# Attention's normalisation moved to ScalarE, and the first layer routed as one group

## The chip, the cores and the metric

The kernel runs on one core of one Trainium2 chip. Its time is the device time of one execution in microseconds; the median of three runs stands for the kernel. A profiled execution has a time of its own, and a span, which reaches from the first to the last instruction of the trace.

The core's engines run side by side, each through its own program in order, and wait for one another at semaphores: TensorE (PE; its weight loads are PEld), VectorE (DVE), ScalarE (ACT), GpSimd (POOL) and SyncE (SP), which issues most of the transfers.

## The reference, cut to what matters

The input is 4096 tokens of 128 numbers in float32. Three layers follow each other: a mixture of experts, an attention, and the same mixture again. LN below has no weights.

```
def moe(y):                               # applied to LN(x)
    n = LN(y) * ln_gamma + ln_beta
    p = softmax(n @ router_w.T)           # 8 experts
    gates = softmax(top2(p));  comb = gates at the two experts, 0 elsewhere
    out = sum_e comb[:, e] * swiglu(n, gate_up_w[e], down_w[e])      # hidden width 384
    return out + swiglu(n, shared_gate_up_w, shared_down_w)              # hidden width 128

def attn(y):                              # applied to LN(x), in windows of 128 tokens
    q, k, v = y @ Wq.T + bq, y @ Wk.T + bk, y @ Wv.T + bv
    s = q @ k.T / sqrt(128);  s = s where it is among its row's 32 largest, else -inf
    o = softmax(s) @ v
    r = leaky_relu(o, 0.01) + y
    return (r - mean(r)) / sqrt(var(r) + eps) * gamma + beta

x = x + 0.5 * moe(LN(x));   x = x + attn(LN(x));   x = x + 0.5 * moe(LN(x))
```

## The kernel before, in words

**Steps and turns.** The tokens are 32 tiles of 128. Four tiles make a step, so each layer has eight steps. The residual `xres` stays on chip. In each mixture a step's rows are normalised, their two experts are picked, and every row is written twice into a buffer in memory, to a place in the region of each of its experts (POOL, `scatter`, one indirect transfer for each tile and choice, L1726). When a list of blocks has been made, the experts work through it. A block is 128 rows of one region: SP loads the rows and the expert's gate and up weights, TensorE turns the rows round (L793) and multiplies them (L800 gate, L809 up, L820 down, 6 products each), ScalarE scales and shifts the turned rows (L1049), takes SiLU (L1052) and copies the result (L1058), VectorE multiplies gate and up (L1543), and POOL writes the result back to memory at the rows' own places (`slot`, L1747). Twelve buffers hold rows and results of blocks, so the load of block B waits for the store of block B - 12.

**Groups and lists.** The steps of a layer are cut into groups. A group has a region of its own for each expert, and each region is filled up to whole blocks, for which a group has seven blocks more than its rows need. `GROUPS = ((3, 5), (8,))`: the first layer has one group of three steps and one of five, 31 and 47 blocks, the second has one of eight, 71. `LISTS` says after which steps a list is made: the last list of a group has all blocks that are left, an earlier one only as many as must be full by then (eight for each step, less seven). A group's last list waits for all its rows to be in memory and for the filling of its regions. `LEVELS` orders the blocks of a last list so that the results of the first steps are complete first: the results of step J are loaded when the blocks up to its level are stored. The list is made by a chain of short VectorE instructions (`block_list`, L1361 to L1428), four of which (L1411 to L1416) go over blocks times bins.

**Turns.** Attention goes by ten turns. Turn s searches the 32 largest scores of step s (VectorE, L1515 and L1520, 32 places in which other work is put by `between`), finishes attention of step s - 1, routes step s - 2 of the second layer, and prepares step s + 1: ScalarE scales the two results of each row by their gates (`gate_rows`, L956), VectorE adds them (`combine`, L1457), and ScalarE normalises (`norm_x`, L964). The exponentials (`exps`, L1030) are ScalarE's last work in a turn, the probabilities and their reciprocal (L1530, L1534) come behind the search on VectorE. The part of a turn that finishes attention is: `leaky`, the statistics of r (`stats_after`), the square root's iteration (`norms_after`), then `scaled` for each of four tiles (L1485, subtract the mean, multiply by gamma), `attended` for each (L1494, multiply by the root and add to the residual), all at places of the search; and `biased` on POOL (L1737), which adds beta to the residual when the step has been normalised. The next turn's `stats_route` waits for `attended`.

**Order.** Each engine's program is an order of its own, written out by hand and by a planner. `WEAVE` gives the planner's part: for each engine a string of counts, and at each call of `turn()` the engine does so many parts of blocks ("z5" is five zeros). On TensorE a block has four parts (turn, gate, up, down), on SP two (rows, weights), on ScalarE three, on VectorE and POOL one. The first attention turn stands in TensorE's program behind 165 parts, some 41 blocks.

**The end.** After the last turn the gates of the second layer are worked out, the results of seven steps are loaded into four buffers, scaled by ScalarE (56 instructions L956) and added by VectorE, and the last step is joined in halves (`last_joins`, L1461) and put out.

## Time and profile before

| | us |
|---|---|
| median of three runs | 546.54 (544.11 to 551.48) |
| the profiled execution, its own time | 548.3 |
| its span | 546.5 |
| TensorE busy | 468.9 (86%), mean granted clock 0.974 |
| VectorE busy | 368.8 (67%) |
| ScalarE busy | 348.1 (64%) |
| POOL busy | 288.6 (53%) |

A share of the whole span says little here, since the stages differ: VectorE is busy about half the time up to 270 us and nearly all of it from there to 440 us. So the profile is read by stretches: the busy time of each engine in a stretch, the count of blocks begun in it, then the instructions of one engine in order of time, with what ended the idle time before each. The clock is a share of the full 2.4 GHz.

### The profile page before, as it was taken

To read this page: it belongs to the slowest core of one execution; us is meant where nothing else is said; L and a number is where in the kernel's file an instruction comes from. 1 tells how busy PE (TensorE), PEld (TensorE's weight loads), DVE (VectorE), ACT (ScalarE), POOL (GpSimd) and SP (SyncE) were. 2 spreads that over 40 slices of the span, in tenths; PEclk is the share of its full clock that TensorE was granted. 3 is DMA by queue.
4 is the path that set the end of the run, shared out by engine and by line. 5 is a ranking of instruction groups with operands and counts; after the bars stand their busy time and mean duration, and the time that the engine had idled before them with its cause. 6 is when DMAs were issued, how large, how long until landed. Compare 5 with 4: busy or idle time off the path is not lost.

```text
span 546.5 us, 13689 instructions
## 1 busy us (share of the span) xinstructions
PE 468.9 (86%) x3662; PEld 427.8 (78%) x3662; DVE 368.8 (67%) x1660; ACT 348.1 (64%) x870; POOL 288.6 (53%) x320
## 2 busy tenths in 40 slices
PE   2496799889997999999989989989998999699960
PEld 1483699888897879798868778887978898699960
DVE  5455654574225578888999989999999967222245
ACT  3374356547458568677887776868665565655586
POOL 2357367777731543233474736284685777544431
PEclk9999798999999999999999989999999999999995
DMA  6962485667658545352844366455554456767787
GB/s 170 303 168 88 169 277 189 213 194 264 230 191 300 188 158 172 139 192 95 271 146 160 108 231 185 160 179 171 170 184 165 158 211 214 257 236 260 244 289 235
DMA packets 79399, 108.42 MB, mean 198 GB/s; under 512 B 10888, under 2 KB 54288, under 8 KB 79328
## 3 DMA queue, kind: packets, MB, share of 16 engines
q1 hardware_dynamic: 68048, 88.33, 48.7%
q0 software_dynamic: 8864, 18.24, 10.2%
q10 hardware_dynamic: 2416, 0.99, 0.8%
q8 instruction: 34, 0.56, 0.4%
q14 instruction: 37, 0.30, 0.2%
HBM read 25.64 MB, written 23.29 MB: 90 GB/s over the span
## 4 chain that ended last, share of the span: by engine, by line
PE 44%; DVE 23%; issue 9%; ACT 9%; DMA 8%; SPq 4%; POOL 1%; ACTq 0%; DVEq 0%; POOLq 0%
PE ps_y L820 10%; PE ps_g L800 10%; PE ps_u L809 5%; PE ps_h L809 5%; DMA raw_dn<-in_dnw 3%; DVE raw_gu L1543 2%; DVE scores L1520 2%; PE w L686 2%; ACT yg L956 2%; DVE top L1515 2%; PE ps_x L793 2%; DVE bn L1163 2%; DMA yg<-results 2%; SPq L475 2%; DMA results<-raw_gu 2%
## 5 line engine op out<-in xcount | busy, mean ns | idle before, releaser
L1747 POOL DMA_INDIRECT results<-raw_gu x149 | 147.5, 990 | 133.6 <-ACT raw_gu L1058 96.1
L1726 POOL DMA_INDIRECT rows<-zz,s_idx x128 | 125.7, 982 | 93.1 <-issue 48.9
L820 PE MATMUL ps_y<-dn_t,raw_gu 128*128 x894 | 128.1, 280 | 10.5 <-ACT raw_gu L1058 9.7
L800 PE MATMUL ps_g<-x_t,raw_dn 128*128 128x128 f32 x894 | 127.3, 279 | 0.0
L820 PEld LDWEIGHTS ps_y<-dn_t,raw_gu 128*128 128x128 f32 x894 | 113.1, 193 | 17.6 <-issue 17.3
L800 PEld LDWEIGHTS ps_g<-x_t,raw_dn 128*128 128x128 f32 x894 | 113.7, 194 | 2.2 <-issue 2.2
L1052 ACT ACTIVATE sil<-ps_g 128x384 f32<-128x384 f32 x149 | 73.3, 492 | 17.5 <-PE ps_g L800 16.9
L1058 ACT COPY raw_gu<-ps_y 128x128 f32<-128x128 f32 x149 | 39.4, 264 | 69.2 <-PE ps_y L820 68.8
L1049 ACT ACTIVATE x_t<-ps_x,bf_c,gf_c 128x128 f32<-128x128 f32 x149 | 68.9, 462 | 21.8 <-PE ps_x L793 21.8
L1543 DVE TENSOR_TENSOR raw_gu<-sil,ps_h 128x384 f32<-128x384 f32 x74 | 40.7, 550 | 49.5 <-PE ps_h L809 34.9
L809 PE MATMUL ps_u<-x_t,raw_dn 128*128 128x128 f32 x450 | 64.1, 280 | 2.3 <-DVE raw_gu L1543 2.3
L1543 DVE TENSOR_TENSOR raw_gu<-sil,ps_u 128x384 f32<-128x384 f32 x75 | 41.2, 550 | 36.8 <-PE ps_u L809 30.2
L809 PE MATMUL ps_h<-x_t,raw_dn 128*128 128x128 f32 x444 | 62.1, 276 | 0.0
L809 PEld LDWEIGHTS ps_u<-x_t,raw_dn 128*128 128x128 f32 x450 | 58.0, 196 | 5.0 <-DVE raw_gu L1543 3.1
L809 PEld LDWEIGHTS ps_h<-x_t,raw_dn 128*128 128x128 f32 x444 | 55.8, 192 | 2.3 <-issue 1.7
L793 PE MATMUL ps_x<-ident,raw_gu 128*128 128x128 f32 x149 | 41.7, 280 | 12.3 <-DMA raw_gu<-rows 11.5
L973 ACT ACTIVATE zz<-xres,nmr,rstd 128x256 f32<-128x256 f32 x64 | 34.8, 595 | 8.7 <-DVE nmr L1230 8.7
L1515 DVE MAX8 top<-scores 128x8 f32<-128x128 f32 x128 | 35.3, 285 | 0.8 <-ACT scores L1019 0.8
L1520 DVE MATCH_REPLACE8 scores<-top,scores 128x128 f32<-128x128 f32 x128 | 34.9, 275 | 0.0
L793 PEld LDWEIGHTS ps_x<-ident,raw_gu 128*128 128x128 f32 x149 | 21.5, 144 | 16.3 <-issue 14.8
L956 ACT ACTIVATE yg<-yg,gates 128x128 f32<-128x128 f32 x96 | 30.8, 400 | 4.1 <-DMA yg<-results 4.1
L1457 DVE TENSOR_TENSOR xres<-xres,yg 128x512 f32<-128x512 f32 x24 | 16.9, 705 | 12.1 <-ACT yg L956 11.7
(228 smaller groups left out, 690.9 us busy)
## 6 DMA issues: line engine op xcount, KB each, us to landing
raw_dn<-gu_t SPq DMA_DIRECT2D x149, 384.0 KB
raw_gu<-rows SPq DMA_DIRECT2D x149, 64.5 KB, 2.8
yg<-results SPq DMA_DIRECT2D x12, 512.0 KB, 4.3
results<-raw_gu POOLq DMA_INDIRECT x149
rows<-zz,s_idx POOLq DMA_INDIRECT x128
out<-xres SPq DMA_DIRECT2D x7, 256.0 KB, 3.5
rows<-pads SPq DMA_DIRECT2D x24, 64.5 KB
raw_dn<-in_dnw SPq DMA_DIRECT2D x1, 1536.0 KB, 15.1
```

The costliest lines, as they stand in the source:

```text
L793: pe.transpose(ps_x[:, 0, :], xin[:, kx, 0:D], ident[:]).then_inc(xT_ps, 1)
L800: t = pe.matmul(ps_g[k][:, c, :], ws[:, k4, c * P:(c + 1) * P], x_t[:, k, :], start=True, stop=True)
L809: t = pe.matmul(ps_us[k][:, c, :], ws[:, k4, FF + c * P:FF + (c + 1) * P], x_t[:, k, :], start=True, stop=True)
L820: t = pe.matmul(ps_y[:, 0, :], h_t[:, k4, c * P:(c + 1) * P], dn[:, bass.ds(off + c * D, D)], start=(c == 0), stop=(c == FC - 1))
L956: act.activation(yg[n][:, k, c, :], yg[n][:, k, c, :], ACT.Copy, scale=gates[:, c, tile + k:tile + k + 1]).then_inc(gated, 1)
L1049: act.activation(x_t[:, k, :], ps_x[:, 0, :], ACT.Identity, bias=bf_c[:], scale=gf_c[:]).then_inc(xT_sb, 1)
L1052: act.activation(sil[:, B % 3, :], ff(ps_g[k]), ACT.Silu).then_inc(sil_done, 1)
L1515: dve.max(top[:, k, eight], src[:, k, :]).then_inc(tk, 1)
L1520: dve.match_replace(wk_s[:, k, :], top[:, k, eight], src[:, k, :], TAKEN).then_inc(tk, 1)
L1543: dve.tensor_tensor(h_t[:, k4, :], sil[:, B % 3, :], ff(ps_us[k]), ALU.mult).then_inc(h_done, 1)
L1726: pool.indirect_dma_start(xs, bass.IndirectOffsetOnAxis(s_idx[n][:, c, k:k + 1], 0), zz[n][:, k, c, :], None).then_inc(scat[n], 16)
L1747: pool.indirect_dma_start(yt, bass.IndirectOffsetOnAxis(xin[:, ky, D:D + 1].bitcast(I32), 0), yb[:, ky, :], None).then_inc(yst[ky], 16)
```

## The change

The first layer becomes one group of eight steps, listed after two, three and eight steps, with levels 3, 4, 6 and 8: 71 blocks for 31 and 47, so 142 in all for 149. The orders of all five engines are written anew. Of POOL's block stores, five instead of twenty stand between the last 40 row transfers of the first layer; of TensorE's parts, 165 stand ahead of the first turn as before, and the turns that follow it have five or six blocks where there were six to nine.

`biased` moves from POOL to VectorE, behind `stats_route`. `scaled` goes. `attended` is two instructions over four tiles (gamma, then the sum), at the end of the turn. Between, ScalarE normalises (`norm_after`, four instructions behind the exponentials) with an offset that VectorE works out (`centre_after`). On ScalarE `norm_x` of the first step now precedes the second step's gates. In the last layer every second step's results are scaled and added by VectorE alone.

```diff
-GROUPS = ((3, 5), (8,))
-LISTS = ((3, 8), (2, 3, 4, 5, 6, 7, 8))
-LEVELS = (3,), (4, 6, 8), (7, 8)
+GROUPS = ((8,), (8,))
+LISTS = ((2, 3, 8), (2, 3, 4, 5, 6, 7, 8))
+LEVELS = (3, 4, 6, 8), (7, 8)
...
+        def scalar_gates(C):
+            return C < STEPS or C % 2 == 1
...
                     for k in range(TB):
                         act.activation(yg[n][:, k, c, :], yg[n][:, k, c, :], ACT.Copy, scale=gates[:, c, tile + k:tile + k + 1]).then_inc(gated, 1)
-                        if k % 2:
-                            turn()
+                        turn()
...
+            def norm_after(A):
+
+                act.wait_ge(nd2, A + 1)
+                for k in range(TB):
+                    act.activation(rr[:, k, :], rr[:, k, :], ACT.Identity, bias=off2[:, k:k + 1],
+                                   scale=rstd[:, AFTER_AT + k:AFTER_AT + k + 1]).then_inc(rg_done, 1)
+                    turn()
...
                 if a in ALONE:
                     gate_rows(a, yg_of(a), a * TB)
+                if a in ALONE:
+                    norm_x(a, chain_alone[a])
                 if p is not None:
                     gate_rows(p, yg_of(p), p * TB)
                 if a in ALONE:
-                    norm_x(a, chain_alone[a])
                     turn_x(a)
...
                 if a is not None:
                     exps(a)
+                if A is not None:
+                    norm_after(A)
             gates_of_layer(1)
             for J in range(LAST_LO):
-                gate_rows(STEPS + J, yg_of(STEPS + J), J * TB)
+                if scalar_gates(STEPS + J):
+                    gate_rows(STEPS + J, yg_of(STEPS + J), J * TB)
...
             def combine(C, n, tile):
 
+                if not scalar_gates(C):
+                    dve.wait_ge(yld[n], 16 * loads_of_yg(C))
+                    before_this = TB * sum(not scalar_gates(c) for c in range(C))
+                    for c in range(2):
+                        for k in range(TB):
+                            if c:
+                                dve.wait_ge(halves, before_this + k + 1)
+                            t = dve.scalar_tensor_tensor(res(tile, k), yg[n][:, k, c, :], gates[:, c, tile + k:tile + k + 1],
+                                                         res(tile, k), ALU.mult, ALU.add)
...
-            def scaled(k, A):
-
-                if k == 0:
-                    dve.wait_ge(ag2, A * TB + TB)
-                dve.scalar_tensor_tensor(rr[:, k, :], rr[:, k, :], mv[:, AFTER_AT + k, 1:2], ga_b[:], ALU.subtract, ALU.mult).then_inc(rg_done, 1)
-                turn()
-
-            def attended(k, A):
-
-                dve.wait_ge(rg_done, A * TB + k + 1)
-                if k == 0:
-                    dve.wait_ge(nw2, A * N_NW + N_NW)
-                    dve.wait_ge(xb_done, A + 1)
-                dve.scalar_tensor_tensor(res(A * TB, k), rr[:, k, :], rstd[:, AFTER_AT + k:AFTER_AT + k + 1], res(A * TB, k),
-                                         ALU.mult, ALU.add).then_inc(x2_done, 1)
+            def biased(A):
+
+                dve.wait_ge(xn_done, A * TB + TB)
+                xr = xres[:, A * TB:A * TB + TB, :]
+                dve.tensor_tensor(xr, xr, wide(ba_b), ALU.add).then_inc(xb_done, 1)
+                turn()
+
+            def centre_after(A):
+
+                dve.wait_ge(ag2, A * TB + TB)
+                dve.wait_ge(nw2, A * N_NW + N_NW)
+                dve.scalar_tensor_tensor(off2[:], mv[:, AFTER_AT:AFTER_AT + TB, 1], -1.0, rstd[:, AFTER_AT:AFTER_AT + TB],
+                                         ALU.mult, ALU.mult).then_inc(nd2, 1)
+                turn()
+
+            def attended(A):
+
+                dve.wait_ge(rg_done, A * TB + TB)
+                dve.tensor_tensor(rr[:], rr[:], wide(ga_b), ALU.mult).then_inc(rs_done, 1)
+                turn()
+                dve.wait_ge(rs_done, A + 1)
+                dve.wait_ge(xb_done, A + 1)
+                xr = xres[:, A * TB:A * TB + TB, :]
+                dve.tensor_tensor(xr, xr, rr[:], ALU.add).then_inc(x2_done, TB)
                 turn()
...
                 if R is not None:
                     stats_route(R, Jr, rt)
+                if A is not None:
+                    biased(A)
...
-                    if after + 2 <= m < after + 2 + TB and A is not None:
-                        scaled(m - (after + 2), A)
...
-                    if after + 2 + N_NORM <= m < after + 2 + N_NORM + TB and A is not None:
-                        attended(m - (after + 2 + N_NORM), A)
+                    if m == after + 2 + N_NORM and A is not None:
+                        centre_after(A)
...
                     for m in range(N_TOP):
                         between(m)
+                if A is not None:
+                    attended(A)
...
             for a, A, J, *_ in TURNS:
-                if A is not None:
-                    biased(A)
                 if J is not None:
                     number(STEPS + J, J % RING, J * TB)
```

## Rows read from the trace of the kernel before

**Rows 1.** Busy time by stretch: engines, clock, DMA share, GB/s.
```profile
205.00:236.00 31.00, 30.14 (x228) 26.64 (x228) 25.39 (x121) 23.49 (x60) 8.59 (x9) 1.00 0.46 157
236.00:265.00 29.00, 27.96 (x230) 25.66 (x229) 25.35 (x137) 21.76 (x59) 7.93 (x8) 1.00 0.48 161
293.00:325.00 32.00, 28.52 (x212) 25.44 (x211) 29.61 (x157) 21.88 (x52) 19.98 (x21) 0.95 0.46 155
475.00:522.00 47.00, 46.46 (x415) 46.20 (x414) 12.00 (x23) 25.63 (x66) 19.99 (x21) 1.00 0.74 251
```

**Rows 2.** The same view for L793 alone, one per block (PE, PEld).
```profile
59.00:110.00 51.00, 5.04 (x17) 2.60 (x17) 0.90 0.68 226
110.00:132.00 22.00, 2.30 (x8) 1.14 (x8) 1.00 0.72 237
132.00:176.00 44.00, 5.05 (x18) 2.57 (x18) 1.00 0.67 230
...
205.00:236.00 31.00, 2.45 (x9) 1.29 (x9) 1.00 0.46 157
```

**Rows 3.** POOL's timeline around its transfers; then L1726 and L1747 by stretch.
```profile
61.64 0.97 POOL L1726 DMA_INDIRECT rows<-zz,s_idx  x1 [6.69 <-DVE s_idx L1316]
...
139.70 0.97 POOL L1726 DMA_INDIRECT rows<-zz,s_idx  x1 [0.30 <-ACT raw_gu L1058]
...
62.00:141.00 79.00, 38.81 (x40) 0.95 0.68 224
...
62.00:141.00 79.00, 19.34 (x20) 0.95 0.68 224
```

**Rows 4.** VectorE's timeline at a routing's end and at block lists.
```profile
108.57 0.22 DVE L1316 TENSOR_REDUCE s_idx<-r 128x8 int32<-128x64 f32 x1
...
118.23 1.33 DVE L1416 TENSOR_REDUCE bs<-scores 128x47 f32<-128x1128 f32 x1
...
434.82 0.16 DVE L1361 TENSOR_SCALAR cnt<-run 128x8 int32<-128x8 f32 x1
...
439.45 0.17 DVE L1428 TENSOR_SCALAR skip_of<-listed 128x8 f32<-128x8 f32 x1
```

**Rows 5.** L1726 in all, and the chain that ended last, at 470 us.
```profile
L1726 POOL DMA_INDIRECT rows<-zz,s_idx x128: 954/967/1456, 20.4 to 465.1; - x128
...
469.63 4.68 DMA raw_gu<-rows
474.75 0.73 PE ps_g L800 x6
```

**Rows 6.** Groups of instructions by line and shape: busy us, mean ns.
```profile
L1543 DVE TENSOR_TENSOR raw_gu<-sil,ps_u 128x384 f32<-128x384 f32 x75 | 41.2, 550 | 36.8 <-PE ps_u L809 30.2 <-ACT sil L1052 6.2
...
L1457 DVE TENSOR_TENSOR xres<-xres,yg 128x512 f32<-128x512 f32 x24 | 16.9, 705 | 12.1 <-ACT yg L956 11.7
...
L964 ACT ACTIVATE xn<-xres,nmr,rstd 128x128 f32<-128x128 f32 x32 | 13.1, 485 | 0.2 <-DVE nmr L1230 0.2
L1485 DVE SCALAR_TENSOR_TENSOR rr<-rr,mv,ga_b 128x128 f32<-128x128 f32 x32 | 12.8, 400 | 0.0
...
L1494 DVE SCALAR_TENSOR_TENSOR xres<-rr,rstd,xres 128x128 f32<-128x128 f32 x32 | 10.7, 335 | 0.0
```

**Rows 7.** Timelines of POOL, VectorE and ScalarE: bias addition, slow instruction, exponentials, reciprocal.
```profile
175.60 1.28 POOL L1737 TENSOR_TENSOR xres<-xres,ba_b 128x512 f32<-128x512 f32 x1 [16.76 <-ACT xn L964]
...
279.83 1.87 DVE L1485 SCALAR_TENSOR_TENSOR rr<-rr,mv,ga_b 128x128 f32<-128x128 f32 x1
...
230.56 0.69 ACT L1030 ACTIVATE ex<-scores,nmax 128x128 f32<-128x128 f32 x2
...
231.69 0.18 DVE L1534 RECIPROCAL rinv<-psum_p 128x4 f32<-128x4 f32 x1
```

**Rows 8.** The end, in VectorE's and POOL's timelines.
```profile
541.36 0.69 DVE L1457 TENSOR_TENSOR xres<-xres,scores 128x512 f32<-128x512 f32 x1 [0.41 <-ACT scores L956]
...
536.36 0.97 POOL L1747 DMA_INDIRECT results<-raw_gu  x1 [2.70 <-ACT raw_gu L1058]
```

More of the change, by code:

```diff
@@ L149 @@
+        z1 1 z12 1 1 z9 1 z24 1 z1 1 z25 1 1 z16 1 z29 1 z9 1 z6 1 z8 1 z26 1 z5 1 z8 1 z4 1 z10 1 z4 1 z1 1 z4 1 z51 1 z6 1 z9 1 z7 1 z5 1 z24 1 z2
+        1 z27 1 z2 1 z16 1 z11 1 z2 1 z10 1 z9 1 z26 1 z7 1 1 z20 1 z2 1 z8 1 z5 1 z10 1 z17 1 z6 1 z2 1 z15 1 z1 1 z9 1 z5 1 z9 1 z10 1 z17 1 z2 1
+        z15 1 z3 1 z4 1 z12 2 z2 1 z17 1 z8 1 z17 2 z4 1 z1 2 z1 6 1 1 13 z1 1 z1 1 z4 1 1 z28""",
     "pool": """
-        z34 1 z1 2 z2 1 1 z2 1 z1 1 z2 1 z6 1 1 z4 1 1 1 2 z1 3 1 z3 13 6 2 22 2 z1 1 z5 3 1 z2 2 z1 1 1 z1 1 4 z3 1 1 z4 1 3 z1 1 z7 7 z7 6 1 3 z8
@@ L151 @@
-        6 1 1 z6 6 z8 4""",
+        z35 2 1 z1 1 z15 1 z16 10 40 z1 2 z3 1 z1 1 z1 1 z3 2 1 1 4 4 1 z5 1 z2 3 1 z1 2 z2 2 2 2 z4 2 z2 6 z8 3 5 z7 7 z8 6""",
 }
@@ L271, in macaron @@
         nmr = sb("nmr", [P, NT])
+        off2 = sb("off2", [P, TB])
         zz = [sb(f"zz{n}", [P, TB, 2, XW]) for n in range(RING)]
@@ L1232, in norms_after @@
             def norms_after(n, A):
+                if n == 0:
+                    dve.wait_ge(ag2, A * TB + TB)
                 newton(n, nw2, A * N_NW, AFTER_AT, AFTER_AT + TB, AFTER_AT + TB)
@@ L1450, in combine @@
             def combine(C, n, tile):
+                if not scalar_gates(C):
[7 more added lines that the diff above has]
+                                                         res(tile, k), ALU.mult, ALU.add)
+                            if not c:
+                                t.then_inc(halves, 1)
+                            elif k:
+                                t.then_inc(cb, 1)
+                            turn()
+                    return
                 xr = xres[:, tile:tile + TB, :]
+                before_this = sum(scalar_gates(c) for c in range(C))
                 for c in range(2):
-                    dve.wait_ge(gated, (2 * C + c + 1) * TB)
+                    dve.wait_ge(gated, (2 * before_this + c + 1) * TB)
                     if c:
@@ L1728, in scatter @@
                         turn()
-            def wide(t):
-                return t[:].rearrange("p (o d) -> p o d", o=1).broadcast_to([P, TB, D])
-            def biased(A):
-                pool.wait_ge(xn_done, A * TB + TB)
-                xr = xres[:, A * TB:A * TB + TB, :]
-                pool.tensor_tensor(xr, xr, wide(ba_b), ALU.add).then_inc(xb_done, 1)
-                turn()
             def slot(B, part):
```

25 lines of the change are left out of this document (12 added, 13 removed).

## The prediction, as it was put on record

> **What bounds the kernel now.** I read by stages, first the busy times by stretch [rows 1], then the count of expert blocks by stretch [rows 2]. A block is one transpose and 18 products on TensorE; in the stretch 475 to 522 us, which has little else, TensorE is busy 46.46 of 47 us with 415 of them, so a block costs 47 × 19 / 415 = 2.15 us where nothing holds it. The program has 149 blocks, 78 in the first layer and 71 in the second.
>
> Before 141 us the bound is POOL. It issues every indirect transfer: 40 of routed rows and 20 of finished blocks between 62 and 141 us, from 61.64 to 139.70, so (139.70 - 61.64) / 60 = 1.30 us each with hardly a pause [rows 3]. TensorE starts only 17 blocks from 59 to 110 us and 8 from 110 to 132 [rows 2].
>
> From about 205 us two engines share the bound. In the turns at 205 to 236 and 236 to 265 us, nine blocks each (the first stands in [rows 2]), TensorE is busy 30.14 of 31 and 27.96 of 29 us, VectorE 25.39 and 25.35. In the turn at 293 it has changed: VectorE 29.61 of 32, TensorE 28.52 [rows 1]. At the end ScalarE's scaling of loaded results is what VectorE waits for (0.41 us before the add at 541.36), and the last block's store waited 2.70 us for ScalarE [rows 8].
>
> **The change part by part.**
>
> *One group in the first layer: seven blocks fewer.* Each expert's region needs filling up once instead of twice, so the first layer has 71 blocks. 7 × 2.15 = 15.1 us less for TensorE. But it is not a plain gain, because of what may start early. Before, the third step closed a group and listed 31 blocks. Now two steps list 9, the third brings them to 17, and the other 54 need the last step's routing and all rows in memory.
>
> When does block 17 start? The new order of POOL's work puts 5 stores among the last 40 row transfers where 20 stood. The last row transfer began at 139.70; without 15 stores it begins at 139.70 - 15 × 1.30 = 120.2. Against this, the extra list after the second step stands in VectorE's queue ahead of the fourth step's statistics and routing. A list of eight blocks ran from 434.82 to 439.45 with two block products of 550 ns in it [rows 4, 6], so about 3.5 us, and POOL already waits 6.69 us for that routing at 61.64 [rows 3]. I add it whole: 123.7. At the second layer's last list the last row transfer began at 465.1, the load of its first block at 469.63, its products at 474.75 [rows 5]: 9.6 us. So block 17 starts at about 133 us. The longer list itself (1728 cells for 1128; four steps of 1.33 us become 2.04, so +2.8; before, it followed the routing at 108.57 and its last such step began at 118.23) ends near 127, before that [rows 4].
>
> TensorE thus has 17 blocks for the time up to 133, where it had started 17 + 8. It loses 8 blocks of time and needs 7 fewer: about 2 us behind. The same holds for the start of attention, which stands behind block 42 in TensorE's order before and after. Before, the 18 blocks up to there took the 44 us from 132 to 176 (2.44 each: POOL stood 16.76 us in the bias addition until 175.60, and stores and loads behind it stood too [rows 2, 7]). Now 25 blocks at 2.15 follow 133: 187, or 11 us later. **+11 us** at the first turn; the seven blocks come back in the next term. Ends: +2, if the early blocks last through the hole, and +15, if the last rows are late or the granted clock falls to its lower level of 1.2 GHz behind the hole (the turn at 293 has a mean of 0.95, about 3 of its 32 us at that level, so 1.6 us lost [rows 1]).
>
> *The turns that TensorE bounded.* The seven blocks are taken from here: the new order puts 6 into each of the turns that had 9 [rows 2]. TensorE's share falls by 3 × 2.15 = 6.5 us per turn. VectorE is next; its 25.4 us lose three block products (0.55 each) and it can't run dense. I take 31 to 26.5 and 29 to 25.5: **-8 us**. Ends: -13 and -3.
>
> *Attention's output.* Per turn VectorE loses four subtract-and-scale instructions (400 ns) and four scale-and-add (335), 2.94 us, and gains three 128x512 ones (bias, gamma, sum; 705 ns) and one tiny one (about 0.16), 2.28 [rows 6]. That is 0.7 us less; instructions that follow each other closely overlap, most the short ones, so it may be nearly nothing: I take 0.4. POOL loses eight additions of 1.28 us. While one ran, a VectorE instruction of the 400 ns kind took 1.87 us [rows 6, 7]. Three of the eight additions met one so; 3 × 1.5 = 4.6 us, gone. The Trainium skill ("SBUF — State Buffer", Who interferes with whom) has it that a VectorE instruction with two SBUF inputs and a GpSimd one that reads SBUF exclude each other for a whole instruction. By that rule all eight could have cost a wait, 10 us; the trace has three, and the sum takes those. In the later turns there is one block product fewer in about every second turn, 0.3 us. In all VectorE can give back 7 × (0.4 + 0.6 + 0.3) = 9 us from the third turn on.
>
> ScalarE gains four normalisations a turn at 485 ns [rows 6], 1.9 us. They stand after the exponentials, and those end late: at 231.25 with VectorE's reciprocal at 231.69 [rows 7]. So at the turn's end VectorE waits up to 1.9 us for them before it multiplies and adds, and behind them on ScalarE stand the next step's gates, which the next combine waits for. What waits on VectorE behind that is the whole next turn. I take 0.6 us a turn, since the reciprocal's work and a shared addition lie beside part of it: 4 of the 9 us come back. **-5 us.** Ends: -10 and +6.
>
> *Last layer's gates.* VectorE takes four of the seven steps (eight 128x128 instructions each, of the 335 ns kind [rows 6]), ScalarE keeps 24 of 56 scalings. VectorE has idle time there and no block waits for it. ScalarE's chain to 541.36 shortens, then the last block decides: its store at 536.36 came 2.70 us late by ScalarE. **-3 us.** Ends: 0 and -4.
>
> Sum: +11 - 8 - 5 - 3 = **-5 us**. The profiled execution took 548.3 us (span 546.5), the median is 546.54, so the sum is 543.3 against the first and, with the same difference, **541.5 us** against the median.
>
> **The rivals.**
>
> *The blocks saved count whole.* If the start of attention is only 2 us later, the sum is +2 - 8 - 5 - 3 = -14: 532.5; with VectorE's 9 us kept too and the early turns at their end, 524. For it: TensorE is the busiest engine and its demand really falls by 15 us; POOL is no bound after the scatter. Against it: the last 54 blocks can't be read before all rows are written, and 17 blocks were started by 110 us. Chance 0.30.
>
> *ScalarE's hand-over becomes the end of each turn.* Place: between the exponentials and VectorE's multiplication by gamma. Now VectorE does the arithmetic of a turn while it waits for nobody. If the four normalisations are late each time, a turn grows by their 1.9 us and by the two instructions behind them, which then run with nothing beside them, 1.4: 3.3 us, eight turns 26, less VectorE's 9. Then +11 - 8 + 17 - 3 = +17: 563.5. It decides from about 2.5 us a turn, where the 20 us of eight turns outweigh VectorE's 9 by two per cent of the time. For it: exponentials that end 0.5 us before the reciprocal. Against: in the turn at 293 ScalarE was busy 21.88 of 32 us, so its queue has room to be early. The Trainium skill ("ScalarE: Activation LUTs", Rules for kernel authors) says to put multiplications and additions on VectorE, not ScalarE; the rows agree on the price of one (485 ns against 335), and the rule would have this rival win. Chance 0.10.
>
> *The hole eats it.* The first turn starts 15 us late, the turns give 11 back: 550. For it: the wait for POOL's rows and the granted clock behind an idle TensorE. Chance 0.15.
>
> **How the numbers follow.** The forecast, a gain of 0 to 11 us, 535.5 to 546.5, has the remaining 0.45. Two per cent, about what a measurement can tell from no change, is 10.9 us: 535.6 and 557.5. Faster: the first rival and a little of the forecast's edge, 0.32. Slower: the second rival and the edge of the third, 0.12. Within: 0.56. Range 527 to 556: it leaves out the far end of the first rival and the second.
>
> **What would show it.** Blocks: 142 transposes into ps_x, with a gap on TensorE that begins at 112 to 118 and ends at 130 to 136 us. The first turn 9 to 13 us later. POOL without a wait for xn. Turns two and three at 25 to 27 us. In the later turns: VectorE's idle time ahead of the gamma multiplication, under 1 us a turn if I am right, about 2 or more in the second rival. At the end the adds no longer wait for ScalarE. The forecast is wrong if the gap is under 8 us, or if the turns from 293 us on change by more than 2 us each.

## The result: 1.7 per cent slower

The changed kernel took 556.32 us in the median (556.29 to 559.22, five runs) beside 547.58 of the kernel before (544.11 to 551.48): a ratio of 1.0167, 95% interval 1.0137 to 1.0198. Timed once more among the experiments (E14) it gave 1.0176 (1.0125 to 1.0226). The forecast was 541.5 us, range 527 to 556: wrong in sign. The profiled execution took 559.22 us, the longest of its runs, so E14's profile (556.7 us, span 554.9) stands beside it below.

Four marks cut an execution: VectorE's first search (its row maximum, L1524 before, L1567 after), the eighth, the last row transfer, the end. Us; the last column is the span.

| profiled execution | first search at | to the eighth | to the last row transfer | to the end | span |
|---|---|---|---|---|---|
| before | 185.8 | 208.4 | 70.9 | 81.4 | 546.5 |
| changed | 201.5 | 201.6 | 72.9 | 81.5 | 557.5 |
| changed again (E14) | 199.0 | 201.7 | 73.0 | 81.2 | 554.9 |

So some 13 to 16 us are lost ahead of the first search, 7 come back in the turns, 2 go again behind them, and the tail gives nothing. From search to search the seven turns went from 27.2, 30.3, 29.7, 31.5, 30.7, 29.8 and 29.3 us to 25.0, 28.7, 25.8, 31.5, 31.7, 30.3 and 28.6: the first three lose 7.7 us together, the last four take 0.8 back.

### The profile after

First the busy times by stretch, columns as in [rows 1]: the second, third and fifth turn, and the stretch that has little but blocks.
```profile
221.00:249.00 28.00, 25.51 (x183) 21.51 (x182) 23.21 (x113) 21.16 (x54) 6.71 (x7) 1.00 0.47 152
249.00:275.00 26.00, 22.57 (x170) 19.33 (x170) 24.23 (x132) 22.52 (x55) 3.29 (x4) 1.00 0.40 137
301.00:332.00 31.00, 26.96 (x198) 23.33 (x197) 27.34 (x144) 22.92 (x57) 20.20 (x21) 0.94 0.39 130
485.00:532.00 47.00, 46.38 (x412) 46.01 (x411) 11.60 (x24) 25.57 (x66) 20.67 (x22) 1.00 0.73 246
```
In the stretch at 301 TensorE is busy 26.96 of 31 us and VectorE 27.34, where VectorE was busy 29.61 of 32 [rows 1]: no engine fills it any more, and the turn is no shorter (31.5 us from the fourth search to the fifth, before and after). Then the blocks begun by stretch (L795, was L793), to be read beside [rows 2].
```profile
59.00:110.00 51.00, 4.15 (x15) 2.14 (x15) 1.00 0.48 159
110.00:132.00 22.00, 0.45 (x1) 0.18 (x1) 0.50 0.44 138
132.00:191.00 59.00, 7.14 (x25) 3.75 (x25) 0.93 0.71 242
221.00:249.00 28.00, 1.63 (x6) 0.85 (x6) 1.00 0.47 152
```
One block between 110 and 132 us where eight began, at a clock of 0.50, and six blocks in the second turn where nine stood. TensorE's timeline around that gap (start, us, line, count, idle time before and its releaser):
```profile
107.01 0.93 PE L822 MATMUL ps_y<-dn_t,raw_gu 128*128 x6
128.40 0.45 PE L795 MATMUL ps_x<-ident,raw_gu 128*128 128x128 f32 x1 [20.46 <-DMA raw_gu<-rows]
128.64 1.51 PE L802 MATMUL ps_g<-x_t,raw_dn 128*128 128x128 f32 x6
...
136.18 1.32 PE L822 MATMUL ps_y<-dn_t,raw_gu 128*128 x6
137.33 0.83 PE L811 MATMUL ps_h<-x_t,raw_dn 128*128 128x128 f32 x6
```
The gap is 20.46 us, and behind it six products take 1.51 us where they take 0.83 from 137.33 on: TensorE was back at 2.4 GHz only 9 us after its work had begun again. That stretch differs between executions; in E14 the gap is as long, and the slow stretch behind it 5 us:
```profile
127.63 0.45 PE L795 MATMUL ps_x<-ident,raw_gu 128*128 128x128 f32 x1 [20.48 <-DMA raw_gu<-rows]
...
133.41 0.83 PE L802 MATMUL ps_g<-x_t,raw_dn 128*128 128x128 f32 x6
```
POOL's timeline at the same time:
```profile
63.17 0.96 POOL L1771 DMA_INDIRECT rows<-zz,s_idx  x1 [10.81 <-DVE s_idx L1331]
...
109.93 1.83 POOL L1771 DMA_INDIRECT rows<-zz,s_idx  x1 [0.30 <-issue]
...
113.32 2.64 POOL L1771 DMA_INDIRECT rows<-zz,s_idx  x1 [0.30 <-issue]
...
121.52 1.20 POOL L1771 DMA_INDIRECT rows<-zz,s_idx  x1 [0.30 <-issue]
123.02 0.98 POOL L1782 DMA_INDIRECT results<-raw_gu  x1 [0.30 <-issue]
```
The last row transfer starts at 121.52 (139.70 in [rows 3]), and block 17 at 128.40 follows 6.9 us later. In the turns, what attention's output now costs (groups from 205 to 403 us: busy us, mean ns | idle before):
```profile
L1519 DVE TENSOR_TENSOR xres<-xres,ba_b 128x512 f32<-128x512 f32 x7 | 4.7, 674 | 0.0
L1533 DVE TENSOR_TENSOR rr<-rr,ga_b 128x512 f32<-128x512 f32 x6 | 4.2, 693 | 3.1 <-ACT rr L997 3.0
L1538 DVE TENSOR_TENSOR xres<-xres,rr 128x512 f32<-128x512 f32 x6 | 4.2, 693 | 0.9 <-DVE rr L1533 0.4
...
L997 ACT ACTIVATE rr<-rr,off,rstd 128x128 f32<-128x128 f32 x24 | 9.8, 479 | 0.0
```
The prices are those of [rows 6]; the wait for ScalarE is 3.0 us in six turns. VectorE's waits from the first to the eighth search, then the first line of the same view before (us in total, times, longest):
```profile
DVE sh L1313 <- PE w L710: 12.0, 9, 3.6
DVE rr L1533 <- ACT rr L997: 3.0, 5, 0.7
DVE raw_gu L1586 <- ACT sil L1061: 1.7, 2, 1.4
...
DVE sh L1298 <- PE w L708: 5.7, 4, 2.3
```
The largest is for TensorE's products of the shared expert (L710, before L708), 12.0 us for 5.7; the one for ScalarE's normalisation is new. At the end, ScalarE's, POOL's and VectorE's timelines:
```profile
536.13 0.98 ACT L958 ACTIVATE yg<-yg,gates 128x128 f32<-128x128 f32 x3 [2.76 <-DMA yg<-results]
...
538.82 0.96 POOL L1782 DMA_INDIRECT results<-raw_gu  x1 [3.96 <-ACT raw_gu L1067]
...
537.88 0.69 DVE L1488 TENSOR_TENSOR xres<-xres,yg 128x512 f32<-128x512 f32 x1 [2.81 <-ACT yg L958]
...
552.98 2.19 DVE L1492 SCALAR_TENSOR_TENSOR xres<-raw_gu,gates,xres 128x128 f32<-128x128 f32 x8 [1.54 <-DMA raw_gu<-results]
```
ScalarE still stands in front of the last blocks' copies (POOL waited 3.96 us for one, 2.70 in [rows 8]), because its scaling waited 2.76 us for a load; and VectorE's additions still wait for that scaling (2.81 us).

### The profile page after: what moved, and what is told of

The parts are those of the page before. It is cut to its first block and busy times, and to the rows that moved or that the text cites. A ratio compares the mean times of both kernels' runs of the same rounds, so it can differ in the third digit from the quotient of the medians.

```text
span 557.5 us, 13228 instructions
## 1 busy us (share of the span) xinstructions
PE 458.9 (82%) x3529; PEld 416.7 (75%) x3529; DVE 366.2 (66%) x1662; ACT 341.9 (61%) x847; POOL 273.2 (49%) x304
## 5 line engine op out<-in xcount | busy, mean ns | idle before, releaser
L1782 POOL DMA_INDIRECT results<-raw_gu x142 | 138.5, 975 | 173.3 <-ACT raw_gu L1067 141.8
L1771 POOL DMA_INDIRECT rows<-zz,s_idx x128 | 129.9, 1015 | 98.3 <-issue 51.4
L802 PE MATMUL ps_g<-x_t,raw_dn 128*128 128x128 f32 x852 | 121.9, 280 | 0.0
L802 PEld LDWEIGHTS ps_g<-x_t,raw_dn 128*128 128x128 f32 x852 | 109.8, 197 | 2.5 <-issue 2.5
L1061 ACT ACTIVATE sil<-ps_g 128x384 f32<-128x384 f32 x142 | 70.1, 493 | 17.1 <-PE ps_g L802 16.7
L1058 ACT ACTIVATE x_t<-ps_x,bf_c,gf_c 128x128 f32<-128x128 f32 x142 | 66.0, 465 | 19.9 <-PE ps_x L795 19.8
L795 PE MATMUL ps_x<-ident,raw_gu 128*128 128x128 f32 x142 | 40.0, 282 | 28.3 <-DMA raw_gu<-rows 24.0
L811 PE MATMUL ps_u<-x_t,raw_dn 128*128 128x128 f32 x426 | 60.1, 278 | 1.4 <-DVE raw_gu L1586 1.4
L811 PEld LDWEIGHTS ps_u<-x_t,raw_dn 128*128 128x128 f32 x426 | 54.4, 194 | 3.7 <-DVE raw_gu L1586 2.3
L795 PEld LDWEIGHTS ps_x<-ident,raw_gu 128*128 128x128 f32 x142 | 20.6, 145 | 30.5 <-issue 25.3
L958 ACT ACTIVATE yg<-yg,gates 128x128 f32<-128x128 f32 x80 | 25.6, 392 | 5.3 <-DMA yg<-results 5.3
L1176 DVE BATCH_NORM_STATS2 bn<-xres 128x6 f32<-128x128 f32 x96 | 20.7, 279 | 2.3 <-DMA xres<-in_x 1.9
```

What stands on the lines that cost most here:

```text
L795: pe.transpose(ps_x[:, 0, :], xin[:, kx, 0:D], ident[:]).then_inc(xT_ps, 1)
L802: t = pe.matmul(ps_g[k][:, c, :], ws[:, k4, c * P:(c + 1) * P], x_t[:, k, :], start=True, stop=True)
L811: t = pe.matmul(ps_us[k][:, c, :], ws[:, k4, FF + c * P:FF + (c + 1) * P], x_t[:, k, :], start=True, stop=True)
L1058: act.activation(x_t[:, k, :], ps_x[:, 0, :], ACT.Identity, bias=bf_c[:], scale=gf_c[:]).then_inc(xT_sb, 1)
L1061: act.activation(sil[:, B % 3, :], ff(ps_g[k]), ACT.Silu).then_inc(sil_done, 1)
L1771: pool.indirect_dma_start(xs, bass.IndirectOffsetOnAxis(s_idx[n][:, c, k:k + 1], 0), zz[n][:, k, c, :], None).then_inc(scat[n], 16)
```

## The experiments

Ratios are to the kernel before, with 95% intervals; stages as in the table above. Orders of one kernel were carried to the other call by call (`WEAVE`), where a call has no counterpart its parts go to the call before it.

| | ratio | first search at | to the eighth | to the last row transfer | to the end |
|---|---|---|---|---|---|
| E1 | 1.0521 (1.0463 to 1.0578) | 189.4 | 223.1 | 77.3 | 82.8 |
| E2 | 1.0511 (1.0460 to 1.0561) | 200.7 | 216.2 | 76.7 | 81.2 |
| E3 | 1.0100 (1.0067 to 1.0133) | 196.7 | 201.8 | 72.8 | 78.0 |
| E4 | 1.0104 (1.0046 to 1.0162) | 198.0 | 201.9 | 72.9 | 81.2 |
| E5 | 1.0214 (1.0175 to 1.0253) | 196.6 | 203.7 | 72.9 | 81.8 |
| E6 | 1.0117 (1.0077 to 1.0157) | 199.6 | 197.8 | 74.6 | 79.4 |
| E7 | 1.0115 (1.0080 to 1.0151) | 199.7 | 201.9 | 72.9 | 77.5 |
| E8 | 1.0301 (1.0259 to 1.0343) | 210.9 | 201.8 | 72.9 | 81.1 |
| E9 | 1.0124 (1.0078 to 1.0171) | 198.8 | 202.6 | 72.9 | 81.2 |
| E10 | 1.0042 (1.0011 to 1.0073) | 197.8 | 197.3 | 74.8 | 79.2 |
| E11 | 1.0024 (0.9993 to 1.0055) | 195.9 | 197.3 | 74.7 | 78.1 |
| E12 | 0.9960 (0.9927 to 0.9992) | 187.9 | 206.4 | 70.0 | 79.6 |
| E13 | 1.0256 (1.0210 to 1.0302) | 188.6 | 214.4 | 71.0 | 82.6 |
| E15 | 0.9980 (0.9950 to 1.0009) | 187.2 | 207.5 | 69.3 | 80.1 |
| E16 | 1.0039 (1.0011 to 1.0067) | 197.8 | 198.3 | 74.6 | 76.1 |
| E17 | 1.0157 (1.0125 to 1.0189) | 199.9 | 200.2 | 73.6 | 80.2 |
| E18 | 1.0578 (1.0536 to 1.0619) | 188.7 | 227.0 | 77.0 | 80.8 |

The first search of one and the same early part (changed, E5, E6, E7, E9, E14, E17) lies between 196.6 and 201.5, so two single executions can differ by up to 5 us in that column by chance. The last column moves by chance too: 78.0 in E3 and 81.5 in the changed kernel, which have the same end.

**E1 and E2: each half of the change under the other's order.**
```diff
# E1, in the changed kernel
-GROUPS = ((8,), (8,))
+GROUPS = ((3, 5), (8,))        # with LISTS, LEVELS and the orders of before
# E2, in the kernel before
-GROUPS = ((3, 5), (8,))
+GROUPS = ((8,), (8,))          # with LISTS, LEVELS and the orders of after
```


> The changed kernel with the first layer's groups, lists and levels of before (149 blocks), and the orders of TensorE, SyncE, POOL and the others carried over from before, call by call: only the part on attention's output and the last layer's gates is left. Theory (the one group costs the time: TensorE stands idle 20 us at 108 to 128 us, at the lower clock for 9 us more, and the first turn is 15 us late): without the group no such gap, the first turn at 176 to 178 us, and the whole at 541 to 549 us, since attention's part is worth between -5 and nothing. Rival (attention's part on ScalarE costs in the later turns): about the same first turn, but 552 us or more.

> The kernel before with the one group of the first layer (lists after two, three and eight steps, 142 blocks) and the changed kernel's orders carried over call by call; attention's output, its bias on POOL and the last gates as before. Theory (the group is the cost): the gap of about 20 us and a first turn at about 191 us, and 553 to 560 us. Rival (attention's part costs): a first turn at 191 us too, but the turns give it back: 541 to 549 us.


577.54 and 576.96 us. E1 fell on the side of its rival, far beyond it; E2 missed both. E1's first search is early, as it should be without the group, and then every turn but the first is long. E2 lost 16.3 us at one place, where ScalarE waited that long for a load of results. Under a borrowed order a part can't be priced this way; E6 and E12 replaced them.

**E3: TensorE kept busy in the gap.**
```diff
                     pe.wait_ge(xT_sb, B + 3)
+                    if B == FIRST[2]:
+                        for _ in range(165):
+                            pe.transpose(ps_x[:, 1, :], ident[:], ident[:])
```


> The changed kernel with 165 transposes of the identity (0.11 us each, 18 us) in TensorE's order ahead of block 17's rows, so that TensorE is not idle in the gap; nothing reads them. Theory (of the 15 us at the first turn, the gap's length is set by the last rows, and the work behind it runs 9 us at 1.2 GHz): the granted clock stays at 2.4 GHz, block 17 still at 128 us, the first turn 4 to 5 us earlier (187 us), and 551 to 553 us in all. Rival one (the rows behind the gap, not the clock, set the pace of what follows): the clock stays up, the first turn within 1 us of 191. Rival two: the first turn is earlier, but the turns T1 to T3 have that much slack and the end does not move (556).


552.10 us, as the theory has it. Busy times of E3 at 108 to 128 and 128 to 137 us, columns as before:
```profile
108.00:128.00 20.00, 17.87 (x164) 17.64 (x163) 12.55 (x20) 2.08 (x4) 15.73 (x15) 1.00 0.35 101
128.00:137.00 9.00, 8.32 (x73) 8.14 (x74) 2.38 (x7) 5.67 (x12) 7.00 (x9) 1.00 0.81 279
```
The clock stays at 1.00, and 73 products are begun in the nine us behind the gap where the changed kernel begins 36 (at 0.50). Block 17 starts at 127.87, the first search at 196.7, the turns are as long as they were. Against the changed kernel the ratio is 1.0100 / 1.0167 = 0.9934, by the two half-widths in quadrature 0.989 to 0.998: 3.7 us, the lower clock's share; E10 against E6, the same edit once more, gives 4.1. The first search alone would not show it, since E5 has it at 196.6 without this edit.

**E4 and E8: block 16's work ahead of block 17's transpose, alone and with 110 idle transposes.**
```diff
-            elif B + 1 < hi:
+            elif B + 1 < hi and B + 1 != FIRST[2]:
                 yield B + 1, 0
...
+            if ahead and B + 1 == FIRST[2]:
+                yield B + 1, 0
```


> The changed kernel with block 17's transpose put behind block 16's own work in the order of the engines. As it is, TensorE waits for block 17's rows with 12 products of block 16 and 18 down products of blocks 14 to 16 behind it in its queue; they are then done at 1.2 GHz, 128.6 to 134.6 and 136.2 to 137.3 us. Theory: they run at 108 to 112 us instead, the gap shrinks to about 16 us, and the first turn is 4 to 6 us earlier; 550 to 553 us in all. Rival (the turns have that much slack, or the ring of rows is what follows at): the first turn earlier by under 2 us, 555 us or more.

> Both remedies for the gap in one: block 17's transpose behind block 16's own work, and 110 transposes of the identity (12 us) ahead of block 17's rows. Theory (the clock costs about 4 us of the first turn's 15, the order of block 17 about 3 to 4 more, one for one at the end): the first turn at 185 to 187 us, 548 to 551 us in all. Rival (the two remedies are the same 4 us twice, since either removes the slow work behind the gap): the first turn at 187 us or later, 552 us.


E4 gave 555.14 us, the rival's, with an interval that overlaps the changed kernel's; it tells little. E8 was 564.97 and missed what was expected; TensorE's timeline of E8 shows why:
```profile
118.22 1.62 PE L807 MATMUL ps_g<-x_t,raw_dn 128*128 128x128 f32 x6 [9.05 <-DMA raw_dn<-gu_t]
...
130.82 13.91 PE L797 MATMUL ps_x<-ident 128*128 128x128 f32 x110
144.56 0.27 PE L800 MATMUL ps_x<-ident,raw_gu 128*128 128x128 f32 x1
```
Block 16 had not been waiting for TensorE's queue but for its own weights, which SyncE loads behind the filling of the regions; its results came as late as the rows, and the idle transposes then held block 17 until 144.56. But that made E8 a test of something else: its first search is 11.9 us behind E14's, all three later stages agree with E14's within 0.1 us, and the span is 11.8 us longer. What the first turn loses, the end loses.

**E16: the gap filled with block 16's real work** (on top of E11, below): its weights loaded before the filling, its ScalarE and VectorE parts moved up, 90 idle transposes (E4's edit, and in the orders:)
```diff
-        33 z1 44 4 6
+        34 z1 43 4 6
```


> The run with attention on VectorE, the clock kept and the shared product later (549.7 us), and block 16's own work brought into the gap: its weights loaded ahead of the filling of the regions, its products ahead of block 17's transpose, its SiLU and results ahead of the gates on ScalarE, and two block products between VectorE's long list steps; 90 idle transposes (10 us) instead of 165. Theory (30 products, 3.4 us, are then done before block 17 instead of behind it, and come through to the end): the first search starts 3 us earlier, 545 to 548 us. Rival (the ring of rows or VectorE's list hold the blocks behind the gap): no earlier, 549 us or more.


548.90 us for E11's 549.72, the rival but for 0.1 us. The work was done by 116.8 us, but the rows of blocks 17 and 18 came one by one, and TensorE waits for each. From 130.8 to 134.2 us the clock is at its lower level too, so E16 does not show what the work in the gap alone is worth.
```profile
129.26 0.33 PE L800 MATMUL ps_x<-ident,raw_gu 128*128 128x128 f32 x1 [0.76 <-DMA raw_gu<-rows]
131.05 0.45 PE L800 MATMUL ps_x<-ident,raw_gu 128*128 128x128 f32 x1 [1.46 <-DMA raw_gu<-rows]
```

**E12: before, with the bias on VectorE and the gates halved, nothing else.**
```diff
-                pool.tensor_tensor(xr, xr, wide(ba_b), ALU.add).then_inc(xb_done, 1)
+                dve.tensor_tensor(xr, xr, wide(ba_b), ALU.add).then_inc(xb_done, 1)
+                if scalar_gates(STEPS + J):
                     gate_rows(STEPS + J, yg_of(STEPS + J), J * TB)
```


> The kernel before (two groups in the first layer, its own orders) with two parts of the change alone: the bias on VectorE instead of POOL, and the last layer's results of every second step scaled and added by VectorE. Attention's normalisation stays on VectorE. Against the run with all of the attention part in this order (578 us) it tells what put those 30 us there. Theory (ScalarE's normalisation at the end of the turn, in an order that is not made for it): 543 to 550 us here. Rival (the bias on VectorE, or POOL's stores that move up without it): 560 us or more.


546.24 us beside 548.15: the theory, and the only kernel here whose interval lies wholly below 1, by a hair. It beats the kernel before and the changed one.

**E6: one group, but attention's output on VectorE inside the search**, as before; the bias stays on VectorE, the gates halved.
```diff
-                    if m == after + 2 + N_NORM and A is not None:
-                        centre_after(A)
+                    if after + 2 <= m < after + 2 + TB and A is not None:
+                        scaled(m - (after + 2), A)
+                    if after + 2 + N_NORM <= m < after + 2 + N_NORM + TB and A is not None:
+                        attended(m - (after + 2 + N_NORM), A)
```


> The changed kernel, one group and its orders, with attention's output computed as before: VectorE subtracts the mean and multiplies by gamma tile by tile inside the search, and scales and adds there; nothing of it on ScalarE or at the turn's end. The bias stays on VectorE. Theory (in the changed kernel VectorE has 3 us of idle time in a turn of 31, so who does this arithmetic does not set the turn): the turns from T3 to T7 within 0.7 us each of the changed kernel's, 553 to 560 us. Rival one (VectorE's work still is the turn): 0.7 us a turn longer and the waits as before, 561 us or more. Rival two (ScalarE's hand-over and the late sum hold the turns): 1 us a turn shorter, 549 us or less.


554.20 us, the theory's time, though two of the later turns are 1.0 us shorter than in E14 (30.5 for 31.5, 27.6 for 28.6). E6 and E12 differ in the group and the orders that come with it: 1.0117 / 0.9960 = 1.0158 (1.011 to 1.021), 8.6 us. The changed kernel and E6 differ in the normalisation: 1.0167 / 1.0117 = 1.0049, an interval that just takes in 1 (0.9999 to 1.010), 2.7 us; but the stretch from the first to the eighth search shows it apart from chance, 197.3 to 198.3 us in the four runs with VectorE's version (E6, E10, E11, E16) and 201.6 to 203.7 in the seven with the change's own. Busy times of E6 from the first to the eighth search and on to the last row transfer, then of E12:
```profile
199.60:397.40 197.80, 178.42 (x1319) 153.94 (x1318) 180.31 (x953) 146.55 (x359) 80.05 (x84) 0.98 0.43 147
397.40:472.00 74.60, 72.51 (x606) 67.80 (x605) 60.52 (x276) 46.30 (x112) 51.74 (x54) 1.00 0.65 217
```
```profile
187.90:394.30 206.40, 194.53 (x1503) 172.70 (x1503) 186.39 (x964) 155.77 (x388) 90.53 (x95) 1.00 0.51 170
394.30:464.30 70.00, 66.52 (x543) 60.96 (x543) 58.60 (x272) 41.83 (x104) 46.95 (x52) 1.00 0.57 187
```
And the blocks that each begins there, by ps_x's transposes, E6 first:
```profile
199.60:397.40 197.80, 12.63 (x46) 6.51 (x45) 0.98 0.43 147
397.40:472.00 74.60, 7.36 (x27) 3.87 (x27) 1.00 0.65 217
```
```profile
187.90:394.30 206.40, 15.32 (x56) 7.83 (x55) 1.00 0.51 170
394.30:464.30 70.00, 6.42 (x23) 3.28 (x23) 1.00 0.57 187
```
Ten blocks fewer between the searches take 16 us off TensorE's busy time (194.53 to 178.42) and 8.6 off the stretch's length, since VectorE, 186.39 and 180.31 us busy, is then the busier of the two. Four of the ten stand behind the eighth search instead, where TensorE is busy 72.51 of 74.60 us: 4.6 us more.

**E7: ScalarE's four normalising instructions left out**, VectorE waiting for its own sum instead.
```diff
-                if A is not None:
-                    norm_after(A)
...
-                dve.wait_ge(rg_done, A * TB + TB)
+                dve.wait_ge(rr_done, A + 1)
```


> The changed kernel without ScalarE's four normalising instructions in each turn; VectorE multiplies the sum that is not normalised by gamma as soon as it comes to it. Output differs by that. It prices ScalarE's part: its 1.9 us a turn and the wait for it (2.4 us in the turns T3 to T6). Theory (the wait for ScalarE is small, and other waits take its place): the turns shorter by under 0.6 us each, 551 to 556 us. Rival (the hand-over, with the gates and rows queued behind it on ScalarE, is what ate VectorE's gain): shorter by 1.5 us or more each, 546 us or less.


554.26 us, the theory's time, but nothing was gained in the turns: 201.9 us from the first to the eighth search. The waits moved: for TensorE's shared product 13.4 us (12.0), for SiLU 3.4 (1.7).

**E9: the shared product multiplied later in the search.**
```diff
-VALUES, AFTER, AFTER_LATE, PICKS, SHARED, SHARED_LATE = 8, 13, 12, 19, 26, 31
+VALUES, AFTER, AFTER_LATE, PICKS, SHARED, SHARED_LATE = 8, 13, 12, 19, 29, 31
```


> The changed kernel with VectorE's multiplication of the shared expert's two products put at place 29 of the search for 26, in each turn that routes. There VectorE waited 3.5 us in the turns T3 to T6 for TensorE's shared product. Theory (VectorE got shorter inside the search and came to that place before its operand was there, so part of what it saved is spent waiting): the wait falls under 1 us, the turns T3 to T7 shorter by 0.4 to 0.9 us each, 552 to 555 us. Rival (the wait only moves on to the probabilities, or to the sums of the shared expert that come later then): turns as they were, 555 us or more.


557.06 us, the rival: the turns are no shorter (202.6). E9's waits from the first to the eighth search:
```profile
DVE sh L1313 <- PE w L710: 8.3, 5, 3.6
DVE rr L1533 <- ACT rr L997: 5.3, 6, 1.0
```
3.7 us of the one wait are gone, 2.3 have come to the other. **E15** did the same in E12:


> The kernel before with the bias on VectorE and the gates halved (546.2 us), and the shared product at place 29 instead of 26; there VectorE waited 2.3 us for it. Theory (under this order VectorE is 94 per cent busy in the later turns, so a wait taken away is time): 543 to 546 us. Rival (as under the changed order, the wait moves on): 546 to 549 us.


545.57 us for 546.24, ratios 0.998 and 0.996: no difference.

**E10 and E11: E3 and E6 together, then with the shared product later.**


> Two earlier edits together: TensorE kept busy in the gap with 165 transposes, and attention's output on VectorE inside the search. Theory (the one acts on the start of the first turn, 4 us, the other on the lengths of the turns, 2 to 4 us, and what the first turn gains comes through to the end): 548 to 551 us, the first turn 3 to 5 us before the changed kernel's and T0 to T7 in about 198 us for 201.6. Rival (both edits end at the same later limit): 552 us or more.

> The one before with the shared multiplication at place 29 as well. Theory: another 0.5 us in each of the turns that route if that wait is left (2.1 us in T3 to T6 with attention on VectorE), 546 to 550 us. Rival: no difference from the one before, or slower, since the shared sums then come late.


550.57 and 549.72 us. E3 and E6 add: 0.9934 × 1.0117 = 1.0050, measured 1.0042. E11 can't be told from E10. With one group that is as good as it got, level with the kernel before.

**E13, E17 and E18: what in attention's part costs.** E13 is E1 without ScalarE's four instructions. E17 and E18 put the normalisation ahead of the exponentials and the two wide instructions at the search's last place, in the changed kernel and in E1:
```diff
+                    if m == N_TOP - 1 and A is not None and a is not None:
+                        attended(A)
```


> The run with the groups and orders of before and all of the attention part (578 us), without ScalarE's four normalising instructions in each turn (output differs by that); VectorE still multiplies by gamma and adds at the turn's end. Theory (ScalarE reaches the normalisation late in that order, and VectorE stands at the turn's end until it comes): 546 to 553 us. Rival (the sum at the turn's end, or the parts of blocks that ScalarE does later in that order, cost it): 565 us or more.

> The changed kernel with ScalarE's normalisation ahead of the exponentials and VectorE's two wide instructions (gamma, sum) at the last place of the search, ahead of the probabilities; in the tenth-but-one turn, which has no search, as before. Same instructions, another place. Theory (the place at the turn's end is what costs: it stands on the way to the next turn's routing): 197 to 199 us from the first search to the eighth for 201.7, 552 to 555 us. Rival (the arithmetic on ScalarE costs wherever it stands, by the other work that it pushes back there): 201 us or more, 556 us or more.

> The same move in the run with the groups and orders of before and all of the attention part (578 us; 223 us from the first search to the eighth). Theory (the place): most of the 30 us comes back, 212 us or less from the first search to the eighth, 552 to 562 us. Rival (an order made without these instructions loses by them at any place): 217 us or more, 570 us or more.


559.46, 556.53 and 578.95 us. E13 is between: of the 31 us between E1 and E12 some 15 (by the ratios) to 18 (by the medians) hang on the four instructions, the rest stays. E17's wait for ScalarE is gone, its turns are 1.5 us shorter in sum, its time the same; E18 is no better than E1, as its rival has it. The place at the turn's end is not what costs most, and that theory falls.

**E5: all of the last gates on ScalarE again.**
```diff
-            return C < STEPS or C % 2 == 1
+            return C < STEPS * 2
```


> The changed kernel with the last layer's results of all seven steps scaled by ScalarE again (56 instructions there, 14 additions on VectorE), the rest of the order as it is. Theory (the tail hangs on the last block, not on the gates): the time from the last row transfer to the end stays at 78 to 82 us, and 555 to 558 us in all. Rival (the halving of the gates is worth the 3 us that were forecast): 559 to 560 us, with ScalarE's scaling again what VectorE's last additions wait for.


559.36 us; 1.0214 / 1.0167 = 1.0046 (0.9997 to 1.010), 2.6 us, the rival's number; but its profiled tail is 81.8 us, the theory's. The profiled execution took 556.77 us, the shortest of its six, so the table of stages cannot show where the difference lies. The halving is worth some 2 to 3 us by the ratio, if it is not chance: the interval just takes in 1.

**E14: the changed kernel again.**


> The changed kernel once more, unaltered, to be compared in one session with the runs beside it: 554 to 559 us by every theory. If the gap's length and the clock behind it vary between executions, as the first turn's start in the runs with the same early part does (196.6 to 201.5 us at the first search's start), this one lies within that.


556.69 us; its profile is the one used above.

## Why the prediction was wrong

The three parts, from E12 - before, E6 - E12 and E14 - E6, stage by stage in us:

| | first search | to the eighth | to the last row transfer | to the end | sum |
|---|---|---|---|---|---|
| bias and gates | +2.1 | -2.0 | -0.9 | -1.8 | -2.6 |
| one group | +11.7 | -8.6 | +4.6 | -0.2 | +7.5 |
| normalisation | -0.6 | +3.9 | -1.6 | +1.8 | +3.5 |
| all | +13.2 | -6.7 | +2.1 | -0.2 | +8.4 |

Each row compares two single executions. By the ratios the three parts are -2.2, +8.6 and +2.7 us.

*The first turn, +11.* Right in mechanism and near in size: 11.7 in E6, 13.2 in E14, 15.7 in the profiled execution, above its end of 15. That the size is so near is partly luck. The gap began at 107.9 (forecast 112 to 118) and ended at 128.4 (130 to 136), some 5 us before the 133 of the sum, because the transfers ended at 121.5 for 123.7 and the rows took 6.9 us for 9.6. The 25 blocks behind it then took the 59 us from 132 to 191, 2.36 each for the 2.15 of the sum, some 5 us more; the two errors cancel. Part of the second is the clock, which stood only in the bounds: 3.7 us by E3. That such a loss comes through to the end one for one, E8 shows.

*The turns that TensorE bounded, -8.* The size held: between E12 and E6 the two turns that were to lose 4.5 and 3.5 us lost 3.5 and 4.0 (1.6 and 3.9 in the changed kernel), all turns to the eighth search 8.6. What failed is the count behind it. It was seven blocks; ten left these turns, and four of them stand behind the eighth search, in the one stretch of turns that TensorE fills. That term, +4.6, was not in the sum at all. TensorE's new order stood in the change, so the blocks could have been counted there to the last turns and not only for the first ones.

*Attention's output, -5.* This is the step that failed worst, by its sign. VectorE did get its work back: 176.88 us busy in E14 from the first to the eighth search against 180.31 in E6. But its waits grew by more, 12.0 us for the shared expert's products where E6 has 8.4, and 3.0 for ScalarE where E6 has none. The busy times of E14 in that stretch, and E6's longest wait:
```profile
199.00:400.70 201.70, 179.26 (x1322) 154.54 (x1321) 176.88 (x923) 155.62 (x383) 81.96 (x84) 0.99 0.43 144
...
DVE sh L1301 <- PE w L710: 8.4, 4, 3.6
```
So the turns took 3.9 us more than E6's, where 5 us less were forecast. The forecast took VectorE's busy time for the length of the turn. It is not: VectorE walks through a turn in a fixed order, meets operands of TensorE and ScalarE on the way, and comes to them earlier when it has less to do. The 0.6 us a turn for ScalarE's hand-over were about right (five waits, 3.0 us); the other wait was not looked for. Taking one of the waits away gave it to another (E9, E7). Which chain sets these turns, the runs don't settle: TensorE was busy 179.26 of E14's 201.7 us, ScalarE 155.62, so no one engine fills them, and a chain through several is likely, but not shown. Under the order of before the same part cost far more (E1 against E12, 31 us), so its price is that of the order it stands in. An order made anew for either version was not tried.

*The bias off POOL.* It was to give 4.6 us of slowed instructions, and these went: the subtraction that took 1.87 us in the kernel before [rows 7] takes 0.35 at most in E12 (the two others were short ones of 0.15 us that took 1.74, not of the 400 ns kind). But there the addition itself costs VectorE eight instructions of 0.67 us, 5.4 us, which the forecast had booked among the three wide ones. By its own prices the move is worth about nothing, and E12, with -2.6 us for bias and gates together, does not speak against that; it does not part the two.

*The last gates, -3.* Not far off by E5 (2.6) and E12 (-1.8 in its tail), though neither stands clear of chance, and not seen in the changed kernel's own tail, where ScalarE's remaining scaling waits for a load ahead of the last blocks' copies. VectorE's additions, which were to wait for ScalarE no more, still wait for it.

*The rivals.* "The hole eats it" (550 us) had the first turn, 15 us late where 13.2 to 15.7 were measured; but it let the turns give 11 back, and they give 4.6 net of what comes behind the eighth search. "The blocks saved count whole" fell at the gap. "ScalarE's hand-over" named the wrong place: the wait there is 0.6 us a turn, not 2.5. The Trainium skill ("ScalarE: Activation LUTs", Rules for kernel authors), which would keep such arithmetic on VectorE, agrees in direction with E6, where VectorE does it and the time is 2.7 us shorter.

## What to carry to other kernels

Work taken off the busiest engine shortens a stage only down to the next engine's busy time, and work moved later is paid again where the stage is full: count it there too. An engine that is 90 per cent busy and walks in a fixed order gives back its saved time only if the operands that it meets next can come earlier; read who is late next at each of its waits. What delays the start of a rigid pipeline comes through to its end (11.9 us and 11.8 in E8), and the lower clock behind a gap adds to the delay.

## What the runs showed of the hardware

An indirect transfer of POOL takes 0.96 us to issue; those at 109.93 and 113.32 took 1.83 and 2.64, two later ones 1.16 and 1.20. VectorE's and POOL's timelines have at these times:
```profile
108.96 1.96 DVE L1426 TENSOR_TENSOR scores<-blk_row,bend 128x1728 f32<-128x1728 f32 x1
110.96 1.95 DVE L1427 TENSOR_REDUCE be<-scores 128x54 int32<-128x1728 f32 x1
...
113.17 1.96 DVE L1430 TENSOR_TENSOR scores<-scores,skip 128x1728 f32<-128x1728 f32 x1
...
118.70 0.42 DVE L1351 TENSOR_TENSOR gt<-lg_all,m_all 128x256 f32<-128x256 f32 x1
...
112.06 0.95 POOL L1771 DMA_INDIRECT rows<-zz,s_idx  x1 [0.30 <-issue]
...
118.79 1.16 POOL L1771 DMA_INDIRECT rows<-zz,s_idx  x1 [0.30 <-issue]
```
The slow issues began under an instruction with two inputs in SBUF and ended 0.8 us after it (111.76, 115.96 and 119.95, behind 110.92, 115.13 and 119.12); the one at 112.06, under the reduction with one input, took 0.95. The Trainium skill ("SBUF — State Buffer", Who interferes with whom) has it that a VectorE instruction with two SBUF inputs contends with a GpSimd instruction that reads SBUF. These rows agree, if the issue of such a transfer, whose row numbers `s_idx` lie in SBUF, counts as one. They put POOL, the bound there, back by some 2.7 us ahead of the last row transfer, which the forecast did not have.

TensorE's clock, by the rows: idle from 107.9 us, at 1.2 GHz from 109.9 to 137.2, 9 us of them with work; in E14 from 112.1 to 132.6, 5 us of them with work. With transposes that nobody reads in the gap it stayed at 2.4 GHz through the gap and behind it (E3).
